# SSM products dealt over six steps instead of four, and half of the SSM output one step later

## The edit

The 36 products are cut at 0, 8, 16, 24, 32, 34, 36: steps 0 to 3 have eight each, and steps 4 and 5 two each. ScalarE's tanh of C moves from step 5 to step 6. VectorE's output `y` was two operations in part 2 of step 8; the first stays there, and the second goes to part 0 of step 9. `WO_STEP` stays at 9.

```diff
@@ -50,10 +50,10 @@
 OUT_STEPS = [5, 11, 28, 29]
 OUT_FREE_STEP = 8
 SSM_MMS = [("u", TAPS - 1, b) for b in range(KB)] + [(c, k, b) for c in "BC" for k in range(TAPS) for b in range(KB)]
-SSM_CUTS = [0, 9, 18, 27, 36]
+SSM_CUTS = [0, 8, 16, 24, 32, 34, 36]
 EXP_STEP = 2
 SERIES_STEP = 3
-CT_STEP = 5
+CT_STEP = 6
 L0_STEPS = [6, 7, 8, 10]
 X1_STEP = 6
 WO_STEP = 9
@@ -828,11 +828,16 @@
                         mark(V.tensor_copy(st0[:, :], states[:, CT - 1, :]))
                         if known == 1:
                             vec.wait_ge(q_id, 3)
-                        for h in range(2):
-                            own = slice(NS * h, NS * (h + 1))
-                            V.scalar_tensor_tensor(out=y[own, :, 2 * h:2 * h + 2], in0=states[own], scalar=spt[own, 1:2],
-                                                   in1=ct.rearrange("p (t n) -> p t n", n=2)[own], op0=ALU.mult, op1=ALU.mult
-                                                   ).then_inc(S["y_ready"], 1)
+                        ssm_out(0)
+                    if s == SERIES_STEP + 6 and part == 0:
+                        ssm_out(1)
+
+                def ssm_out(h):
+
+                    own = slice(NS * h, NS * (h + 1))
+                    V.scalar_tensor_tensor(out=y[own, :, 2 * h:2 * h + 2], in0=states[own], scalar=spt[own, 1:2],
+                                           in1=ct.rearrange("p (t n) -> p t n", n=2)[own], op0=ALU.mult, op1=ALU.mult
+                                           ).then_inc(S["y_ready"], 1)
 
                 def series(out_, in_, c, x_):
```

## What the kernel has to compute

```python
x = x + rnn(x)       # h = tanh(x_t @ Wx + b + h @ Wh), 1024 sequential steps
x = x + ssm(x)       # below
x = x + lstm(x)      # four gates of width 512, 1024 sequential steps
x = x + low_rank(x)  # x @ (base + A_n B_n^T) for each batch row n

# ssm, N = 64 states, conv of 4 taps with cond as its weights:
conv = conv_b + sum(x_pad[:, k:k + L, :] * conv_w[k, 0] for k in range(4))
B_t = softplus((conv @ Wp + bp)[..., :64]); C_t = tanh((conv @ Wp + bp)[..., 64:])
u = x @ Ws + bs
state = decay * state + dt * B_t * u     # step by step
y = C_t * state
out = y @ Wo + bo
```

## The kernel as it stood

| what | value |
|---|---|
| median of 3 runs | 3904.15 us (3904.12 to 3905.38) |
| the profiled execution, its own time | 3902.77 us |
| its span in the trace | 3900.9 us |
| granted TensorE clock, mean | 0.997 |
| PE busy | 3624.2 us (93%) |
| DVE (VectorE) busy | 3258.3 us (84%) |
| ACT (ScalarE) busy | 1648.3 us (42%) |
| POOL (GpSimd) busy | 775.4 us (20%) |
| chain that ended last | DVE 53%, PE 41% |

### Profiler output for the unedited kernel

How to read it: one execution, slowest core, us unless ns; L and a number is a source line. 1 busy time by engine, 2 the same in 40 slices (tenths; PEclk the granted TensorE clock), 3 DMA queues, 4 the chain that set the end, 5 groups by cost and what they waited for, 6 DMA issues and landing times.

```text
span 3900.9 us, 255334 instructions
## 1 busy us (share of the span) xinstructions
PE 3624.2 (93%) x110596; PEld 3057.5 (78%) x110596; DVE 3258.3 (84%) x19155; ACT 1648.3 (42%) x8244; POOL 775.4 (20%) x3623
## 2 busy tenths in 40 slices
PE   7899999999999999999999999999999999999875
PEld 5688788888888888888888888888888888877754
DVE  6688888888888888888888888888888888888766
ACT  4244444444444444444444444444444444444332
POOL 0122122222222222222222222222222222212111
PEclk9999999999999999999999999999999999999999
DMA  7100000000000000000000000000000000000000
GB/s 277 49 7 7 10 10 10 8 9 7 10 10 10 10 7 7 10 10 10 10 7 7 10 10 10 10 8 9 7 10 10 9 10 7 7 7 7 7 6 8
DMA packets 19109, 63.32 MB, mean 16 GB/s; under 512 B 3958, under 2 KB 4526, under 8 KB 14914
## 3 DMA queue, kind: packets, MB, share of 16 engines
q1 hardware_dynamic: 17692, 46.67, 3.7%
q10 hardware_dynamic: 294, 0.33, 0.0%
HBM read 38.48 MB, written 8.39 MB: 12 GB/s over the span
## 4 chain that ended last, share of the span: by engine, by line
DVE 53%; PE 41%; issue 4%; DMA 1%; ACT 1%; SPq 0%; ACTq 0%; DVEq 0%; POOL 0%; POOLq 0%
PE ps_lstm L1027 33%; DVE lstm_sums L745 19%; DVE ps_lstm L750 8%; DVE lstm_ig_fc L756 6%; DVE rnn_sums L854 5%; DVE lstm_gates_2c L761 5%; DVE lstm_h_parts L785 3%; PE ps_rnn L1066 2%; DVE lstm_h_scaled L778 2%; DVE lstm_h_parts L781 2%; PE ps_lstm_in_b L1108 2%; PE ps_ssm L1108 1%; PE ps_lstm_in_a L1171 1%; DMA layer_plus_2I<-in_L_cond_w 1%; DVE rnn_h_parts L900 1%
## 5 line engine op out<-in xcount | busy, mean ns | idle before, releaser
L1027 PE MATMUL ps_lstm<-lstm_Wh_parts,lstm_h_parts 128*20 128x256 f16 x65472 | 1974.7, 273 | 236.3 <-DVE lstm_h_parts L785 156.7
L1027 PEld LDWEIGHTS ps_lstm<-lstm_Wh_parts,lstm_h_parts 128*20 128x20 f16 x65472 | 1546.5, 91 | 639.7 <-DVE lstm_h_parts L785 484.9
L745 DVE STREAM_TRANSPOSE lstm_sums<-ps_lstm 128x256 f32<-128x256 f32 x2048 | 912.8, 446 | 206.6 <-PE ps_lstm L1027 178.1
L487 ACT ACTIVATE lstm_gates_2c<-ps_lstm 128x32 f32<-128x32 f32 x2048 | 403.8, 197 | 1421.2 <-DVE ps_lstm L750 1421.2
L351 POOL COPY lstm_sums<-lstm_in 128x32 f32<-128x32 f32 x2048 | 424.2, 210 | 1749.1 <-DVE ps_lstm L750 1749.1
L1066 PE MATMUL ps_rnn<-rnn_Wh_parts,rnn_h_parts 128*20 128x128 f16 x32736 | 637.1, 220 | 22.8 <-DVE rnn_h_parts L900 20.9
L1066 PEld LDWEIGHTS ps_rnn<-rnn_Wh_parts,rnn_h_parts 128*20 128x20 f16 x32736 | 548.3, 92 | 55.2 <-DVE rnn_h_parts L900 37.6
L750 DVE TENSOR_REDUCE ps_lstm<-lstm_sums 128x32 f32<-128x96 f32 x2048 | 555.0, 271 | 35.2
L496 ACT ACTIVATE lstm_tanh_c<-lstm_gates_2c 128x8 f32<-128x8 f32 x2048 | 419.2, 205 | 254.4 <-DVE lstm_gates_2c L761 254.4
L781 DVE TENSOR_TENSOR lstm_h_parts<-lstm_o_scaled,lstm_tanh_c 128x8 f16<-128x8 f32 x2048 | 334.3, 163 | 129.3 <-ACT lstm_tanh_c L496 45.2
L492 ACT ACTIVATE lstm_o_scaled<-lstm_gates_2c 128x8 f32<-128x8 f32 x2048 | 427.4, 209 | 32.1
(11 more groups left out here) (186 smaller groups left out, 2662.7 us busy)
## 6 DMA issues: line engine op xcount, KB each, us to landing
layer_plus_2I<-in_L_cond_w SPq DMA_DIRECT2D x16, 1024.0 KB, 6.6
out<-out_rows SPq DMA_DIRECT2D x128, 64.0 KB, 1.6
x_rows<-in_x SPq DMA_DIRECT2D x31, 256.0 KB
lstm_Wx<-in_L_cond_Wh SPq DMA_DIRECT2D x1, 4096.0 KB, 17.8
lstm_Wx<-in_L_cond_Wx SPq DMA_DIRECT2D x1, 4096.0 KB, 13.6
layer_plus_2I<-in_L_cond_Wh SPq DMA_DIRECT2D x1, 1024.0 KB, 8.5
rnn_Wx<-in_L_cond_Wx SPq DMA_DIRECT2D x1, 1024.0 KB, 10.9
lstm_in<-in_L_cond_w SPq DMA_DIRECT2D x1, 1024.0 KB, 9.9
```

The source lines that it names most:

```text
L745: return mark(V.transpose(tr[h][s % 2][:, :, 0:QC], psL[h][:, 0:HW].rearrange("p (g c) -> p g c", c=QC)))
L1027: ins = mm(psL[h][QC * j:QC * j + LO + NB, 0:HW], hls[:, k, :], whl[:, k, h, e, j, :], start=(k == 0 and e == 0), stop=(k == KB - 1 and e ...
```

## Timing with the edit

New time over old: 1.0099, so slower.

The kernel after took 3945.68 us (median of 5 runs, 3941.91 to 3947.08) against 3904.61 us before (5 runs, 3904.12 to 3907.87): a ratio of 1.0099, interval 1.0089 to 1.011. It is 41 us slower.

A forecast was written before the change was run, and what follows sets the result against it. The prediction took the closed loop between TensorE and VectorE as the bound. It summed (1.21 + 0.14) x 31 chunks to 42 us and put down 3945 us, slower, range 3930 to 3956 us.

The forecast's parts named there:

- The shorter slots in steps 0 to 3: TensorE, steps 0 to 3: fewer SSM products bring about nothing, since the loop itself needs the 3.59 us step.
- Two more products: TensorE, step 4, behind the transposes: two products of about 0.14 us each overrun the 0.13 us gap by about 0.14 us.
- the prediction's sum: Whole kernel: 1.21 us for step 10's later start plus 0.14 us for step 4, times 31 chunks, 42 us together.
- Step 5: TensorE, step 5: expected to hold its two SSM products; no cost was put on it.
- the hidden state of half 0 in step 9: VectorE, step 9: gets there about 0.1 us sooner, as step 8 lost an operation; already counted in the 1.21 us.
- start step 10 1.21 us later: TensorE, in order, does the product with Wo after the late y, beginning step 10 near 2070.03 instead of 2068.82.
- No later step: Steps behind the late start of step 10: none has slack to give the 1.21 us back.

## Afterwards

### Why the prediction was right

The prediction was 3945 us, and 3945.68 us was measured. The main cause is a wait of TensorE. The second half of `y` (the output of the SSM on VectorE) was moved behind the very operation that releases step 10, while the product of `y` with Wo stayed in step 9. TensorE therefore stood idle for 1.16 us, then did that product, and only then began the recurrent products of step 10. Step 9 took 5.03 us instead of 3.73, 1.30 us more in each of 31 chunks, which is 40 us where the medians differ by 41. With the move of `y` alone, and the products cut as before, the kernel was 39.8 us slower. With everything as in the change but the product with Wo in step 10 and an RNN product in its place, the time was that of the kernel before (ratio 1.0004, 0.9994 to 1.0013).

That a waiting matmul holds back those behind it is in the trace: the hidden state was ready at 2090.95, TensorE stood idle until 2091.32, and the first LSTM product began at 2092.41, behind the product with Wo. The Trainium skill, page "TensorE: Matmul & The Clock Gate", section "Step-by-step: what each phase is for", says that matmuls stay in program order, and that only weight loads are pulled ahead; this trace agrees with the first.

Step by step, each with what the prediction held:

- The shorter slots in steps 0 to 3 were to bring about nothing. True of the usual step, which is 3.60 us with nine products and with eight. This step of the prediction missed the irregular waits of TensorE that have no engine behind them. In the two profiled executions the time of steps 0 to 3 was 6.8 us less after. With the new cuts alone it was 4.2 us less, and the kernel as a whole was no faster (ratio 0.9997, 0.9987 to 1.0006), as step 4 took the gain back. Over all six traces, the part of these steps above 3.595 us was 12.1 and 14.3 us with nine products a slot, and 5.3 to 7.9 us with eight. That a slot which fills the step has no room for such a wait, and a shorter one has, fits this and was not tried by itself.
- Two more products were to overrun step 4 by about 0.14 us. It was 0.18 us (3.77 against 3.59), and in 29 chunks, not 31: the last two have no transposes to share the slot with. That is 5.2 us against the 4.3 us of the prediction's sum. (Two products of 0.14 us less the gap of 0.13 us make 0.15 us, not 0.14.) Step 5 did hold its two products, as predicted.
- VectorE was to form the hidden state of half 0 in step 9 about 0.1 us sooner, as step 8 lost an operation. It was 0.11 us.
- TensorE was to start step 10 1.21 us later. It was 1.30 us. The operation on `y` began 0.20 us behind the start of the one ahead of it (2090.98 against 2090.78), 0.03 us after its end. The sum had it begin about 0.08 us behind that start, as the scan did in the same place of step 8 (2064.93 against 2064.84). A sign of it stood in the trace of the kernel before: there too the second half of `y` began only 0.03 us after the end of the first half.
- No later step was to give it back. Step 10 took 3.60 us, and in the steps behind it nothing changed.
- The clock. The sum has no term for it. That was right for a wait of 1.16 us, behind which the granted clock stayed at 1.00, but nothing was said for it beforehand: with the second half of `y` moved further still, behind the hidden state of half 1, the wait was 1.75 us, the clock fell in 21 of 31 chunks and the kernel was 88.6 us slower than before.

The sum came out as close as it did in part by luck, because terms offset each other: 40.4 us for step 9 (37.5 in the sum), 5.2 us for step 4 (4.3), and 6.8 us less in steps 0 to 3 (0). The sum's 42 us on top of the median before, 3904.15 us, also make 3946 us, not the 3945 us that was put down.

### What to carry to other kernels

When an operation is moved by one slot, look at its consumer on the other engine and ask what stands in that engine's queue behind it. Here 0.3 us of VectorE's work cost 1.3 us a chunk, because the wait put 1.1 us of other products in the way of the recurrence. Put the consumer at least one slot behind its producer, with work that reads nothing of it between them. In this loop the usual step gave nothing for a shorter slot where the slot had already ended in time (3.60 us with nine products and with eight), and a slot that ran over made the step longer (3.77 us instead of 3.59). Count the irregular waits too: with the new cuts alone, what they no longer cost was about what the overrun took.

### What the runs showed of the hardware

- The cost of a wait on TensorE can jump. In the kernel after, an idle stretch of 1.16 us in each chunk left the clock at 1.00. With the second half of `y` put behind the hidden state of half 1 the stretch was 1.75 us, and the granted clock fell behind it in 21 of 31 chunks (0.53 over step 10 of one of them). That cost together some 33 us, more than the 19 us by which the waits themselves grew. The Trainium skill, page "TensorE: Matmul & The Clock Gate", section "Why this matters for your kernels", warns of idle gaps between bursts of matmuls. The run with the later `y` agrees in direction, but its gap of 1.75 us is shorter than the gap that the section names; the measurement decides.
- TensorE shows waits with no engine behind them in steps 0 to 3: 33 of at least 0.15 us in the loop's chunks of the six traces. With nine products a slot, 24 of 25 stand amid the row of small fp32 products (0.43 us once in step 2), with eight all 8 amid the LSTM's products behind it (up to 0.28 us). All are in the second of the loop's two bodies. The part of steps 0 to 3 above 3.595 us was, for the chunks in the loop, 6.9 and 8.7 us in the two traces with nine products a slot, and 0.4, 5.0, 3.8 and 1.4 us in the four with eight. The packets of the profile's instruction queue point at a cause. Each carries 16 KB, and in the loop one landed every 4.2 us in the median, never less than 3.2 us behind the last; in all 33 cases one had landed 1.20 to 1.62 us before TensorE went on. So TensorE may have waited for its own instructions; no run tried it, and why only the second body is hit stays open.
- Two small operations on VectorE, one behind the other and 0.17 us each, often start 0.08 to 0.12 us apart, the first still running. The first half of `y`, on partitions 0 to 63, overlapped with the operation ahead of it in every chunk (0.07 us behind the start of the copy of the state). The second half, on partitions 64 to 127, never did: in all six traces and all chunks it began 0.03 us after the end of the operation ahead of it, and in all but one chunk of each trace the operation behind it began 0.03 us after its own end. No run tried what holds it.
